# An embedding, two LSTM encoders, an LSTM decoder and a mixture of experts on one core: the encoder loops turn at another place, the embedding's low parts change engine, and the decoder's cell state lies in PSUM

## The chip, the core and the metric

The kernel runs on one core of a Trainium2 chip. The metric is the device time of one execution in microseconds: 1956.43 us before the change, the median of 3 runs (1955.35 to 1956.7). Five engines work in parallel, each through its own queue in program order: TensorE (PE, matmuls; its weight loads are listed as PEld), VectorE (DVE), ScalarE (ACT), GpSimd (POOL), and SyncE (SP), which here only starts DMAs. Engines wait for each other through semaphores. TensorE writes into PSUM, eight banks of 2 KB per partition; VectorE and ScalarE can read and write both PSUM and SBUF.

## The reference, cut to what matters

```python
def reference(x, ...):                       # x: 16 sequences of 512 token ids
    h = tok(x)                               # 9 neighbouring rows of the table per token, einsum with W: a 576 x 64 product, + b
    h = h + attn(layernorm(h))
    h = h + ffn(layernorm(h))                # top 2 of 6 experts, three layers each, width 64
    return h
def attn(x, ...):                            # hidden size 128, 512 steps
    h_fwd = lstm(x @ Wf + bf, Uf)            # last hidden state, first step to last
    h_bwd = lstm(x @ Wb + bb, Ub, reverse=True)
    latent = concatenate([h_fwd, h_bwd])
    dec = lstm(broadcast(latent, 512) @ Wd + bd, Ud, return_sequences=True)
    return dec @ Wo + bo
def step(h, c, xw):                          # of each LSTM
    i, f, g, o = split(xw + h @ U)
    c = sigmoid(f) * c + sigmoid(i) * tanh(g)
    h = sigmoid(o) * tanh(c)
```

## The kernel before, in words

The 16 sequences lie beside each other: a step of an LSTM works on tiles of 128 (hidden) x 16 (sequence). A float32 operand of a matmul is split into a float16 high part and a float16 low part (`hi`/`lo` of weights, `hhi`/`hlo` of the hidden state, `rT_hi`/`rT_lo` of embedding rows), and three products are added in PSUM.

**One step of one LSTM.** TensorE adds 12 products to the gates' pre-activations, which a seed matmul has filled with input and bias (`recur`, `seed_input`, L513): eight as soon as `hhi` is there, four once `hlo` is there. ScalarE takes the gates out of PSUM (`act_step`, L391 to L395: `gf`, `gi`, the tanh into `gfc`, `go`). VectorE multiplies f by the old cell state (`forget`, L842), and one scan writes i*g + f*c into `cs` (`cell`, L848; each element of `cs` is a pair, the second half being c). ScalarE takes tanh(c) into `tc` (`act_cell`, L399). VectorE makes the hidden state twice, float16 and float32 (`hidden`, L853 and L855), and later their difference (`low`, L860).

**The encoder.** Both directions run interleaved, forward (`d = 0`, names ending in f) and backward (names ending in b), so a step has two half-steps. A pair is a body of 8 steps, 16 half-steps. There are 64 pairs: a loop of 28, four written out, a loop of 32. In each half-step ScalarE runs gates, embedding work, tanh, and VectorE runs `forget`, the other direction's `low`, `cell`, embedding work, `hidden`. The loop turn of VectorE stands behind `hidden`, that of ScalarE behind the tanh, that of TensorE ahead of the forward product of a step.

**The embedding beside it.** The first half of the encoder also computes the embedding, two chunks of 128 tokens a pair, one from each end of the sequences, each in eight pieces `h` = 0 to 7 put into successive half-steps. GpSimd gathers 128 x 576 table rows by indirect DMA; TensorE transposes them into PSUM banks `pA` and `pB` in five pieces; ScalarE copies each piece out twice, in float32 (`rowsT`) and float16 (`rT_hi`), eight instructions a chunk (L418 to L429); GpSimd subtracts the two into `rT_lo`, 128 x 640 in one instruction (L298); TensorE multiplies by the split conv weights into `pB`; VectorE adds the bias into `hx` (L784) and normalizes (L789 to L810); GpSimd makes `h1 = hx + bo` (L302) and the power for 1/sqrt (L306). Six chunks are done ahead of the encoder, which is the ramp.

**Biases and decoder weights.** Biases of both encoders, of the decoder and of the third expert layer are loaded as rows on partitions 0, 32 and 64, split into three bfloat16 parts (VectorE in the ramp for the encoders, L821 to L837; GpSimd for the others), and enter PSUM by a matmul of `ones` with `bpart`. The decoder's weights are scaled and split on GpSimd after its last embedding work (`prep`, L356 to L367).

**The decoder.** One LSTM of 512 steps in 64 chunks of 8; each chunk also projects the chunk before it and runs its router and experts. Here a step's engines wait for each other in turn.

Of the kernel before, what the change touches and what calls it, by code (L numbers as in the profile page):

```python
# [38 lines left out]
BODY = 1  # L39
LEAD = 6  # L40
LEAST = -1.0e30


def tower(nc, ids, table, conv_w, conv_b, w_in, u_in, b_in, wd, ud, bd, wo, bo,
          r_w1, r_b1, r_w2, r_b2, e_w1, e_b1, e_w2, e_b2, e_w3, e_b3, out):
    with ExitStack() as ctx:
# [25 lines left out]
        bob = sb("bob", [P, D])  # L72
# [69 lines left out]
        pC, pD = z_igo[1]  # L142

# [8 lines left out]
        s_zero = sem("s_zero")  # L152
        s_scaled = sem("s_scaled")
# [67 lines left out]
        ENC_B, DEC_B, E3_B = (0, 1), 2, 3  # L221
        SMALL = 16 * 10
# [4 lines left out]
        def _(sp):  # L227
# [11 lines left out]
            sp.dma_start(raw[:, WDF, :], wd[0:H, :]).then_inc(s_lstm, 16)  # L239
            sp.dma_start(raw[:, WDB, :], wd[H:2 * H, :]).then_inc(s_lstm, 16)  # L240
            sp.dma_start(raw[:, WO, 0:D], wo).then_inc(s_lstm, 16)

            sp.wait_ge(s_zero, 2)
            for q in (0, 32, 64):
                for j, b in enumerate((b_in[0], b_in[1], bd)):
                    sp.dma_start(brow[q:q + 1, j, :], b.rearrange("(a n) -> a n", a=1)).then_inc(s_small, 16)
                sp.dma_start(brow[q:q + 1, E3_B, 0:NE * D], e_b3.rearrange("(a e) d -> a (e d)", a=1)).then_inc(s_small, 16)
            sp.wait_ge(s_const, 14)
# [19 lines left out]
        def _(pool):  # L268
# [22 lines left out]
            def embed(j, i, q, t, c, n):  # L291


                if c:
                    pool.wait_ge(e_evac, SEED * (j + 6))
                    if not isinstance(j, int) or j > -5:
                        pool.wait_ge(e_conv, SEED * (j + 5))
                    nc.gpsimd.tensor_tensor(rT_lo[:], rowsT[:], rT_hi[:, 1 - q, :], ALU.subtract).then_inc(e_split, SEED)  # L298
                if n:
                    chunk = i + 2 if q == 0 else NCH - 3 - i  # L300
                    wait_apart(e_hx, SEED * (j + 5))
                    nc.gpsimd.tensor_tensor(h1[:, bass.ds(chunk, 1), :].rearrange("p c d -> p (c d)"), hx[:], bob[:], ALU.add).then_inc(e_h1, SEED)  # L302
# [13 lines left out]
            def consts(k):  # L316
# [8 lines left out]
                if k == 2:  # L325
                    nc.gpsimd.memset(ebase[:], math.e).then_inc(s_const, 1)
                    nc.gpsimd.iota(iota[:], [[1, NPAD]], channel_multiplier=0, allow_small_or_imprecise_dtypes=True).then_inc(s_const, 1)
                    pool.wait_ge(s_const, 16)
                    nc.gpsimd.memset(fx[:, D:D + 1], 1.0).then_inc(s_const, 1)
                    pool.wait_ge(s_const, 17)  # L330
                    nc.gpsimd.memset(w1[D:D + 1, PAIRS, RH:RH + 1], 1.0).then_inc(s_const, 1)
                    pool.wait_ge(s_const, 18)
                    nc.gpsimd.memset(wr2[RH:RH + 1, NE:NPAD], LEAST).then_inc(s_const, 1)
                    pool.wait_ge(s_const, 19)

            for j in range(-LEAD, 0):
# [707 lines left out]
```

## Time and profile before

| What | us |
|---|---|
| median of 3 runs | 1956.43 |
| the profiled execution, its own time | 1957.23 |
| its span, first to last instruction | 1955.4 |
| TensorE busy (matmuls) | 1615.7 |
| VectorE busy | 1438.0 |
| ScalarE busy | 1108.2 |
| GpSimd busy | 387.2 |

The span is what the rows below are counted from; 1.8 us of the execution lie outside it. No engine is busy all the time, and busy shares are means over stages with different limits, so each stage has to be read by itself. TensorE's granted clock is 1.00 in every stage, its upper level, 2.4 GHz.

### The profile page before, as it was taken

How to read it: one execution, taken by the hardware profiler on the slowest of the kernel's cores; microseconds unless marked ns; L12 is line 12 of the kernel's file. 1: busy time of each engine (PE TensorE's matmuls, PEld its weight loads, DVE VectorE, ACT ScalarE, POOL GpSimd, SP SyncE). 2: the span in 40 equal slices, each digit the busy share in tenths (PEclk: the TensorE clock that was granted, in tenths of full speed). 3: DMA queues.
4: the chain of work that ended last, by engine and by line, in shares of the span. 5: the costliest groups of instructions: out<-in, count | busy, mean ns of one | idle time of the engine just before them, and what ended most of it. 6: DMA issues, size and time to landing. Idle time of an engine off the chain costs nothing.

```text
span 1955.4 us, 77899 instructions
## 1 busy us (share of the span) xinstructions
PE 1615.7 (83%) x25141; PEld 1305.2 (67%) x25141; DVE 1438.0 (74%) x9765; ACT 1108.2 (57%) x8906; POOL 387.2 (20%) x488
## 2 busy tenths in 40 slices
PE   4889888889868888888886888888888888888887
PEld 2777777777756666666665666666676766666665
DVE  5888888888876666666665777777777777777776
ACT  3677767777645555555554554545454555454544
POOL 5444444443340000000000111111111111111111
DMA  3111111111000000000000000000000000000000
GB/s 99 37 36 36 31 36 36 36 36 30 25 2 1 0 0 0 0 0 0 0 0 1 3 2 3 2 3 2 3 2 3 2 3 2 3 3 2 3 2 4
DMA packets 17616, 23.84 MB, mean 12 GB/s; under 512 B 12577, under 2 KB 12581, under 8 KB 17582
## 3 DMA queue, kind: packets, MB, share of 16 engines
q0 software_dynamic: 5120, 18.88, 3.4%
q1 hardware_dynamic: 12462, 4.54, 1.0%
q8 instruction: 17, 0.28, 0.1%
q14 instruction: 17, 0.14, 0.0%
HBM read 21.32 MB, written 2.10 MB: 12 GB/s over the span
## 4 chain that ended last, share of the span: by engine, by line
DVE 37%; PE 31%; ACT 22%; issue 9%; DVEq 0%; POOL 0%; ACTq 0%; POOLq 0%
PE z_igo_f L513 10%; DVE csf L848 8%; ACT tcf L399 7%; DVE hhif L853 6%; PE z_f_f L513 6%; DVE hhib L853 5%; DVE gfcf L842 5%; PE pB L513 5%; ACT gff L391 4%; ACT tcb L399 4%; PE z_igo_b L513 4%; DVE csb L848 3%; PE pA L584 2%; DVE h32b L855 2%; DVE h32f L855 2%
## 5 line engine op out<-in xcount | busy, mean ns | idle before, releaser
L399 ACT ACTIVATE tcf<-csf 128x16 f32<-128x16 f32 x1024 | 223.4, 218 | 348.3 <-DVE csf L848 345.4
L513 PEld LDWEIGHTS z_igo_f<-hhif,hi 128*128 128x128 f16 x3072 | 222.2, 105 | 286.7 <-DVE hhif L853 273.4
L513 PE MATMUL z_igo_f<-hhif,hi 128*128 128x16 f16 x3072 | 312.0, 182 | 109.7 <-DVE hhif L853 52.3
L391 ACT ACTIVATE gff<-z_f_f 128x16 f32<-128x16 f32 x1024 | 185.1, 181 | 280.6 <-PE z_f_f L513 267.3
L853 DVE SCALAR_TENSOR_TENSOR hhif<-gof,tcf 128x16 f16<-128x16 f32 x1024 | 181.4, 177 | 168.4 <-ACT tcf L399 133.2
L513 PE MATMUL z_igo_f<-hhif,lo 128*128 128x16 f16 x3072 | 288.5, 175 | 0.0
L842 DVE TENSOR_TENSOR gfcf<-gff,csf 128x16 f32<-128x16 f32 x1024 | 176.1, 172 | 150.1 <-ACT gff L391 143.8
L853 DVE SCALAR_TENSOR_TENSOR hhib<-gob,tcb 128x16 f16<-128x16 f32 x512 | 161.8, 316 | 115.5 <-ACT tcb L399 111.0
L848 DVE TENSOR_TENSOR_SCAN csf<-gif,gfcf 128x32 f32<-128x32 f32 x1024 | 227.5, 222 | 24.4
L513 PE MATMUL z_igo_f<-hlof,hi 128*128 128x16 f16 x3072 | 233.9, 175 | 0.0
L513 PE MATMUL z_igo_b<-hhib,hi 128*128 128x16 f16 x1536 | 155.5, 182 | 93.5 <-DVE hhib L853 58.6
L513 PEld LDWEIGHTS z_igo_f<-hhif,lo 128*128 128x128 f16 x3072 | 231.7, 109 | 0.0
L513 PEld LDWEIGHTS z_igo_b<-hhib,hi 128*128 128x128 f16 x1536 | 109.7, 104 | 172.8 <-DVE hhib L853 169.3
L513 PE MATMUL z_f_f<-hlof,hi 128*128 128x16 f16 x1024 | 198.3, 194 | 3.8 <-DVE hlof L860 2.8
L860 DVE TENSOR_TENSOR hlof<-h32f,hhif 128x16 f16<-128x16 f32 x1024 | 184.8, 180 | 17.5
L395 ACT ACTIVATE gof<-z_igo_f 128x16 f32<-128x16 f32 x1024 | 197.5, 193 | 0.0
L375 POOL TENSOR_TENSOR ex<-ebase,dl 128x8 f32<-128x8 f32 x64 | 105.4, 1647 | 455.7 <-DVE dl L926 455.7
L373 POOL TENSOR_TENSOR rstd<-ve,halfneg 128x1 f32<-128x1 f32 x64 | 34.9, 546 | 786.8 <-DVE ve L978 786.8
L393 ACT ACTIVATE gif<-z_igo_f 128x16 f32<-128x16 f32 x1024 | 188.5, 184 | 0.1
L399 ACT ACTIVATE tcb<-csb 128x16 f32<-128x16 f32 x512 | 111.2, 217 | 134.6 <-DVE csb L848 132.4
L394 ACT ACTIVATE gfcf<-z_igo_f 128x16 f32<-128x16 f32 x1024 | 185.0, 181 | 0.0
L513 PE MATMUL z_f_f<-hhif,hi 128*128 128x16 f16 x1024 | 178.5, 174 | 0.0
(216 smaller groups left out, 6298.3 us busy)
## 6 DMA issues: line engine op xcount, KB each, us to landing
out_h<-yout SPq DMA_DIRECT2D x64, 32.0 KB
rows<-in_table,idx_c POOLq DMA_INDIRECT x62, 3.5
raw<-in_L_attn_Wd SPq DMA_DIRECT2D x2, 256.0 KB, 6.6
raw<-in_L_attn_Uf SPq DMA_DIRECT2D x1, 256.0 KB, 4.0
raw<-in_L_attn_Ub SPq DMA_DIRECT2D x1, 256.0 KB, 4.6
raw<-in_L_attn_Ud SPq DMA_DIRECT2D x1, 256.0 KB, 5.7
raw<-in_L_attn_Wf SPq DMA_DIRECT2D x2, 128.0 KB, 6.8
raw<-in_L_attn_Wb SPq DMA_DIRECT2D x2, 128.0 KB, 6.7
```

The source lines that it names most:

```text
L375: nc.gpsimd.tensor_tensor(ex[:], ebase[:], dl[:], ALU.pow).then_inc(f_ex, 1)
L391: a.activation(gf[d][:], z_f[d][:, k * B:(k + 1) * B], ACT.Sigmoid, scale=1 / S).then_inc(af_, 1)
L393: a.activation(gi[d][:, :, 1], z[:, 0:B], ACT.Sigmoid, scale=1 / S)
L394: a.activation(gfc[d][:, :, 0], z[:, B:2 * B], ACT.Tanh, scale=1 / S).then_inc(ai_, 1)
L395: a.activation(go[d][:], z[:, 2 * B:3 * B], ACT.Sigmoid, scale=1 / S).then_inc(ao_, 1)
L399: nc.scalar.activation(tc[d][:], cs[d][:, :, 1], ACT.Tanh).then_inc(at_, 1)
L513: return nc.tensor.matmul(o, l, r, start=start, stop=True, skip_group_check=True)
L842: v.tensor_tensor(gfc[d][:, :, 1], gf[d][:], cs[d][:, :, 1], ALU.mult).then_inc(dp_, 1)
L848: v.tensor_tensor_scan(cs[d][:].rearrange("p b k -> p (b k)"), gi[d][:].rearrange("p b k -> p (b k)"), gfc[d][:].rearrange("p b k -> p (b ...
L853: v.scalar_tensor_tensor(out=hhi[d][:, s, :], in0=go[d][:], scalar=HS, in1=tc[d][:], op0=ALU.mult, op1=ALU.mult).then_inc(dhi_, 1)
L855: v.scalar_tensor_tensor(out=h32[d][:], in0=go[d][:], scalar=HS, in1=tc[d][:], op0=ALU.mult, op1=ALU.mult).then_inc(dh_, 1)
L860: v.tensor_tensor(hlo[d][:, s, :], h32[d][:], hhi[d][:, s, :], ALU.subtract).then_inc(dlo_, 1)
```

## The change

The change has five parts.

1. **Low parts of the embedding rows on VectorE.** ScalarE copies each transposed piece once, as float16, in three instructions a chunk. VectorE makes the low part straight from PSUM, in four instructions a chunk (`low_rows`: 64x128, 128x128, 128x128, 128x256), placed in pieces 3, 5, 6 and 7. ScalarE gets the copy of `hx` into `h1` (piece 1) and the float16 cast of the normalized row (piece 7), and `bo` moves into a matmul of the decoder's projection. GpSimd keeps the gather and the power.
2. **The loops rotated.** VectorE's body begins with `hidden` and ends with the first `forget`, `low`, `cell` and embedding piece of the next pair; ScalarE's body begins with the tanh and ends with the next pair's first gates. What stands ahead of the first `hidden` is done once ahead of the loop. The order within a half-step is the same.
3. **Biases as columns.** They are loaded as 128 x 12 columns, split there, and turned into three rows by 12 matmuls with an identity and three copies on ScalarE.
4. **Decoder weights.** They are split in the last pair of the first half: a copy on ScalarE and a subtraction on VectorE for each of 13 pieces, one a half-step, in place of the work on GpSimd. The decoder's bias is added by VectorE when the constant pre-activation is read out.
5. **The decoder's cell state in PSUM.** `c_dec` is 32 columns of the bank `z_f[1]`, which the decoder doesn't use otherwise; scan, `forget` and tanh use it in place of `cs`.

```diff
+        c_dec = z_f[1][:, 0:2 * B].rearrange("p (b k) -> p b k", k=2)
 # GpSimd, embed
-                if c:
-                    pool.wait_ge(e_evac, SEED * (j + 6))
-                    nc.gpsimd.tensor_tensor(rT_lo[:], rowsT[:], rT_hi[:, 1 - q, :], ALU.subtract).then_inc(e_split, SEED)
                 if n:
-                    wait_apart(e_hx, SEED * (j + 5))
-                    nc.gpsimd.tensor_tensor(h1[:, bass.ds(chunk, 1), :]..., hx[:], bob[:], ALU.add).then_inc(e_h1, SEED)
 # ScalarE
-        def act_cell(d, at_, dc_, n):
+        def act_cell(d, c_, at_, dc_, n):
             nc.scalar.wait_ge(dc_, n)
-            nc.scalar.activation(tc[d][:], cs[d][:, :, 1], ACT.Tanh).then_inc(at_, 1)
+            nc.scalar.activation(tc[d][:], c_[:, :, 1], ACT.Tanh).then_inc(at_, 1)
                     if h == 5:
                         act.wait_ge(e_tr, c + SEED * 7)
-                        nc.scalar.activation(rowsT[:, 0:2 * P], pA[:, 0:2 * P], ACT.Copy, scale=SX)
-                        nc.scalar.activation(rT_hi[:, q, 0:P], pA[:, 0:P], ACT.Copy, scale=SX)
+                        nc.scalar.activation(rT_hi[:, q, 0:2 * P], pA[:, 0:2 * P], ACT.Copy, scale=SX).then_inc(e_hi, SEED // 2)
                     if h == 6:
-                        nc.scalar.activation(rT_hi[:, q, P:3 * P], pA[:, P:3 * P], ACT.Copy, scale=SX)
-                        nc.scalar.activation(rowsT[:, 2 * P:3 * P], pA[:, 2 * P:3 * P], ACT.Copy, scale=SX)
+                        act.wait_ge(e_lo, c + SEED * 6 + SEED // 2)
+                        nc.scalar.activation(rT_hi[:, q, 2 * P:4 * P], pA[:, 2 * P:4 * P], ACT.Copy, scale=SX).then_inc(e_hi, SEED // 2)
+                if n:
+                    if h == 1:
+                        act.wait_ge(e_hx, c + SEED * 5)
+                        nc.scalar.activation(h1...[:, bass.ds(col, D)], hx[:], ACT.Copy).then_inc(e_h1, SEED)
+            def pair(i, t, n, x, prep=False, last=False):
+                for k in range(2 * STEPS):
+                    s, d = divmod(k, 2)
+                    embed(2 * (s % SEED) + d, i, s // SEED, t, n, x[s // SEED])
+                    if prep:
+                        dec_hi(k)
+                    act_cell(d, cs[d], at[d], dc[d], i + s + 1)
+                    if not last or k < 2 * STEPS - 1:
+                        gates(i, k + 1)
 # TensorE, decoder, s == 0
+                            mm(pA[:, 0:D], ones[0:PARTS, :], bpart[:, BO_COL:BO_COL + D], start=True)
 # VectorE
+            def low_rows(q, cols, src, rows_k, done_, by):
+                v.scalar_tensor_tensor(out=rT_lo[0:rows_k, q, cols], in0=src, scalar=SX, in1=rT_hi[0:rows_k, q, cols],
+                                       op0=ALU.mult, op1=ALU.subtract).then_inc(done_, by)
                 if h == 0:
+                    if x:
+                        dve.wait_ge(e_xnhi, c - SEED)
+                        v.tensor_tensor(xn[:, D:2 * D], xn32[:], xn[:, 0:D], ALU.subtract).then_inc(e_xn, SEED)
+                if t:
+                    if h == 5:
+                        dve.wait_ge(e_hi, c + SEED + SEED // 2)
+                        low_rows(q, slice(0, P), pA[:, 0:P], P, e_lo, SEED // 2)
+                    if h == 6:
+                        dve.wait_ge(e_hi, c + 2 * SEED)
+                        low_rows(q, slice(P, 2 * P), pA[:, P:2 * P], P, e_lo, SEED // 2)
+                    if h == 7:
+                        low_rows(q, slice(2 * P, 4 * P), pA[:, 2 * P:4 * P], P, e_split, SEED)
+            def front(i, k, t, norm, x, prep=False):
+                s, d = divmod(k, 2)
+                forget(d, cs[d][:], af[d], dp[d], n)
+                low(...)
+                cell(d, cs[d][:], dp[d], ai[d], dc[d], n)
+                embed(2 * (s % SEED) + d, i, s // SEED, True, t, norm, x[s // SEED])
+                if prep:
+                    dec_lo(k)
+            def pair(i, now, after):
+                for k in range(2 * STEPS):
+                    hidden(d, s, at[d], dhi[d], dh[d], i + s + 1)
+                    if k < 2 * STEPS - 1:
+                        front(i, k + 1, *now)
+                    elif after:
+                        front(i + STEPS, 0, *after)
 # VectorE, decoder
-                        forget(0, daf, ddp, n)
-                        cell(0, ddp, dai, ddc, n)
+                        forget(0, c_dec, daf, ddp, n)
+                        cell(0, c_dec, ddp, dai, ddc, n)
```

How the order moves is shown at three places. The first is ScalarE at the turn of the first encoder loop, before; `gfcb`, `gob` are the backward gates, `tcb` is the backward tanh, the last two rows are the turn.

```order
L394 ACTIVATE gfcb<-z_igo_b 128x16
L395 ACTIVATE gob<-z_igo_b 128x16
L428 ACTIVATE rowsT<-pA 128x128
L429 ACTIVATE rT_hi<-pA 128x128
L399 ACTIVATE tcb<-csb 128x16 [waits dc_b]
L455 REGISTER_ALU
L455 COMPARE_AND_BRANCH
```

The same place of ScalarE now, where `xn` is the cast of the normalized row:

```order
L401 ACTIVATE xn<-xn 128x64 [waits e_xn32]
L371 ACTIVATE tcb<-csb 128x16 [waits dc_b]
L362 REGISTER_ALU
L363 ACTIVATE gff<-z_f_f 128x16 [waits zf_f]
L365 ACTIVATE gif<-z_igo_f 128x16 [waits zi_f]
L366 ACTIVATE gfcf<-z_igo_f 128x16
L367 ACTIVATE gof<-z_igo_f 128x16
L445 REGISTER_ALU
L445 COMPARE_AND_BRANCH
```

The turn stood between a tanh and the next gates; it now stands between gates and the tanh that waits for VectorE's scan. The second place is VectorE at the turn of the same loop, before (`hhib` and `h32b` are the backward hidden state, `csb` is the scan, which is printed as a scalar_tensor_tensor):

```order
L848 SCALAR_TENSOR_TENSOR csb<-gib,gfcb 128x32 [waits ai_b,dp_b]
L810 TENSOR_TENSOR xn<-xn 128x64
L853 SCALAR_TENSOR_TENSOR hhib<-gob,tcb 128x16 [waits at_b]
L855 SCALAR_TENSOR_TENSOR h32b<-gob,tcb 128x16
L878 REGISTER_ALU
L878 COMPARE_AND_BRANCH
```

And VectorE at that turn now:

```order
L841 TENSOR_TENSOR gfcf<-gff,csf 128x16 [waits af_f]
L859 TENSOR_TENSOR hlob<-h32b,hhib 128x16 [waits dh_b]
L847 SCALAR_TENSOR_TENSOR csf<-gif,gfcf 128x32 [waits ai_f,dp_f]
L792 TENSOR_TENSOR xn<-xn 128x64 [waits e_xnhi]
L797 SCALAR_TENSOR_TENSOR hx<-pB,convb 128x64 [waits e_h1,e_conv]
L899 REGISTER_ALU
L899 COMPARE_AND_BRANCH
```

VectorE's turn stood between `hidden` and `forget`; it now stands behind the first embedding piece, ahead of the `hidden` that waits for the tanh. The third place is VectorE in pieces 5 and 6 of a chunk, before (`xn` is the normalized row and its cast):

```order
L848 SCALAR_TENSOR_TENSOR csb<-gib,gfcb 128x32 [waits ai_b,dp_b]
L800 TENSOR_SCALAR xn<-hx,mv,rstd 128x64 [waits e_rstd]
L853 SCALAR_TENSOR_TENSOR hhib<-gob,tcb 128x16 [waits at_b]
L855 SCALAR_TENSOR_TENSOR h32b<-gob,tcb 128x16
L841 REGISTER_ALU
L842 TENSOR_TENSOR gfcf<-gff,csf 128x16 [waits af_f]
L860 TENSOR_TENSOR hlob<-h32b,hhib 128x16 [waits dh_b]
L848 SCALAR_TENSOR_TENSOR csf<-gif,gfcf 128x32 [waits ai_f,dp_f]
L803 REGISTER_ALU
L806 CAST xn<-xn 128x64 [waits e_xnT]
```

And pieces 5 and 6 now:

```order
L847 SCALAR_TENSOR_TENSOR csb<-gib,gfcb 128x32 [waits ai_b,dp_b]
L820 REGISTER_ALU
L782 SCALAR_TENSOR_TENSOR rT_lo<-pA,rT_hi 128x128 [waits e_hi]
L852 SCALAR_TENSOR_TENSOR hhib<-gob,tcb 128x16 [waits at_b]
L854 SCALAR_TENSOR_TENSOR h32b<-gob,tcb 128x16
L840 REGISTER_ALU
L841 TENSOR_TENSOR gfcf<-gff,csf 128x16 [waits af_f]
L859 TENSOR_TENSOR hlob<-h32b,hhib 128x16 [waits dh_b]
L847 SCALAR_TENSOR_TENSOR csf<-gif,gfcf 128x32 [waits ai_f,dp_f]
L782 SCALAR_TENSOR_TENSOR rT_lo<-pA,rT_hi 128x128 [waits e_hi]
L852 SCALAR_TENSOR_TENSOR hhif<-gof,tcf 128x16 [waits at_f]
```

The normalization has moved one piece earlier and its cast to ScalarE; in their place stand subtractions from PSUM that wait for ScalarE's copy in the same half-step, with the hidden state queued behind them.

## Rows read from the trace of the kernel before

**Rows 1.** Busy time by stage: from:to us, length, engines with counts, clock, DMA, GB/s.

```profile
0.00:45.50 45.50, 16.26 (x161) 11.88 (x161) 23.97 (x62) 16.56 (x68) 26.63 (x51) 1.00 0.39 107
45.50:549.10 503.60, 447.42 (x8436) 365.00 (x8434) 418.31 (x2819) 353.72 (x2927) 204.74 (x295) 1.00 0.12 33
549.10:586.00 36.90, 24.58 (x484) 18.77 (x481) 27.86 (x160) 17.35 (x163) 15.53 (x15) 1.00 0.01 2
586.00:1050.50 464.50, 384.65 (x7654) 298.78 (x7653) 313.31 (x2558) 275.75 (x2555) 0.00 (x0) 1.00 0.00 0
1050.50:1955.40 904.90, 742.77 (x8416) 610.81 (x8416) 654.61 (x4166) 444.78 (x3200) 140.35 (x128) 1.00 0.01 2
```

**Rows 2.** Timeline of VectorE: start, duration, engine, line, instruction, [idle before <-releaser].

```profile
301.55 0.18 DVE L853 SCALAR_TENSOR_TENSOR hhif<-gof,tcf 128x16 f16<-128x16 f32 x1 [0.28 <-ACT tcf L399]
...
302.07 0.29 DVE L800 TENSOR_SCALAR xn<-hx,mv,rstd 128x64 f32<-128x64 f32 x1
302.44 0.17 DVE L853 SCALAR_TENSOR_TENSOR hhib<-gob,tcb 128x16 f16<-128x16 f32 x1
...
304.21 1.30 DVE L853 SCALAR_TENSOR_TENSOR hhib<-gob,tcb 128x16 f16<-128x16 f32 x1 [0.17 <-ACT tcb L399]
...
312.55 1.40 DVE L853 SCALAR_TENSOR_TENSOR hhib<-gob,tcb 128x16 f16<-128x16 f32 x1 [0.17 <-ACT tcb L399]
```

**Rows 3.** Timeline of GpSimd in the same stretch.

```profile
304.09 1.38 POOL L298 TENSOR_TENSOR rT_lo<-rowsT,rT_hi 128x640 f16<-128x640 f32 x1 [0.98 <-ACT rT_hi L429]
312.53 1.38 POOL L298 TENSOR_TENSOR rT_lo<-rowsT,rT_hi 128x640 f16<-128x640 f32 x1 [1.07 <-ACT rT_hi L429]
```

**Rows 4.** Timeline of VectorE: first hidden state of the last written-out pair, and of the next.

```profile
571.79 0.18 DVE L853 SCALAR_TENSOR_TENSOR hhif<-gof,tcf 128x16 f16<-128x16 f32 x1 [0.28 <-ACT tcf L399]
586.02 0.18 DVE L853 SCALAR_TENSOR_TENSOR hhif<-gof,tcf 128x16 f16<-128x16 f32 x1 [0.28 <-ACT tcf L399]
```

**Rows 5.** Timeline of ScalarE at a turn of the second encoder loop.

```profile
802.59 0.22 ACT L399 ACTIVATE tcb<-csb 128x16 f32<-128x16 f32 x1 [0.35 <-DVE csb L848]
802.97 0.18 ACT L391 ACTIVATE gff<-z_f_f 128x16 f32<-128x16 f32 x1 [0.16 <-issue]
```

**Rows 6.** Timeline of VectorE at the same turn.

```profile
802.93 0.17 DVE L855 SCALAR_TENSOR_TENSOR h32b<-gob,tcb 128x16 f32<-128x16 f32 x1
803.31 0.18 DVE L842 TENSOR_TENSOR gfcf<-gff,csf 128x16 f32<-128x16 f32 x1 [0.21 <-ACT gff L391]
```

**Rows 7.** Groups by line and shape: count | busy us, mean ns | idle before, releaser.

```profile
L855 DVE SCALAR_TENSOR_TENSOR h32f<-gof,tcf 128x16 f32<-128x16 f32 x1024 | 172.8, 169 | 0.0
L784 DVE SCALAR_TENSOR_TENSOR hx<-pB,convb 128x64 f32<-128x64 f32 x64 | 14.2, 223 | 9.3 <-PE pB L513 9.3
L425 ACT ACTIVATE rT_hi<-pA 128x256 f16<-128x256 f32 x64 | 25.8, 404 | 0.0
L399 ACT ACTIVATE tcf<-csf 128x16 f32<-128x16 f32 x1024 | 223.4, 218 | 348.3 <-DVE csf L848 345.4
L391 ACT ACTIVATE gff<-z_f_f 128x16 f32<-128x16 f32 x1024 | 185.1, 181 | 280.6 <-PE z_f_f L513 267.3 <-issue 5.0
L956 DVE MAX8 p<-pr 128x8 f32<-128x8 f32 x64 | 10.9, 170 | 1.0 <-issue 0.3
L984 DVE MAX8 m<-pA 128x8 f32<-128x8 f32 x64 | 10.5, 163 | 1.9 <-PE pA L513 1.9
L513 PE MATMUL pA<-lo,hhif 128*128 128x64 f16 x64 | 15.5, 242 | 0.0
```

**Rows 8.** Chain that ended last, in the ramp: start, us, what.

```profile
31.67 2.03 issue
...
38.67 2.27 DVE bp_mid L833
...
43.02 0.66 PE z_igo_f L513 x9
```

**Rows 9.** Timeline of GpSimd: the last instruction of its preparation for the decoder.

```profile
563.60 2.11 POOL L367 TENSOR_TENSOR bpart<-brest,bp_mid 1x1024 bf16<-1x1024 f32 x1
```

**Rows 10.** Timeline of one decoder step: ScalarE's tanh, then VectorE.

```profile
1504.26 0.21 ACT L399 ACTIVATE tcf<-csf 128x16 f32<-128x16 f32 x1 [0.28 <-DVE csf L848]
1504.00 0.23 DVE L848 TENSOR_TENSOR_SCAN csf<-gif,gfcf 128x32 f32<-128x32 f32 x1
1504.51 0.18 DVE L853 SCALAR_TENSOR_TENSOR hhif<-gof,tcf 128x16 f16<-128x16 f32 x1
```

More of the change, by code:

```diff
@@ new lines, in _ @@
+            gates(0, 0)
+            with act.Fori(0, T // 2 - 4 * STEPS, STEPS) as i:
+                pair(i, True, True, (True, True))
+            pair(T // 2 - 4 * STEPS, True, True, (True, True))
+            pair(T // 2 - 3 * STEPS, False, True, (True, True))
+            pair(T // 2 - 2 * STEPS, False, False, (True, False))
+            pair(T // 2 - STEPS, False, False, (False, False), prep=True)
+            with act.Fori(T // 2, T - STEPS, STEPS) as i:
+                pair(i, False, False, (False, False))
@@ L466, in relu1 @@
+            pair(T - STEPS, False, False, (False, False), last=True)
             def relu1(i, j):
@@ L637, in _ @@
                     seed_input(d, g, 0, P if d == 0 else NCH * P + SEED * B)
-            with pe.Fori(0, (NCH // 2 - 4) // BODY) as i:
-                for k in range(BODY):
-                    pair(BODY * i + k, True, (True, True), (True, True))
+            with pe.Fori(0, NCH // 2 - 4) as i:
+                pair(i, True, (True, True), (True, True))
             pair(NCH // 2 - 4, True, (True, True), (True, True))
@@ L644, in _ @@
             pair(NCH // 2 - 1, False, (False, False), (False, False))
-            with pe.Fori(NCH // 2 // BODY, NCH // BODY) as i:
-                for k in range(BODY):
-                    pair(BODY * i + k, False, (False, False), (False, False))
-            pe.wait_ge(s_prep2, PREP2)
+            with pe.Fori(NCH // 2, NCH) as i:
+                pair(i, False, (False, False), (False, False))
+            pe.wait_ge(s_prep2, len(DEC_PIECES))
             for d in range(2):
@@ L787, in embed @@
+                if h == 1 and n:
                     if not steps:
@@ new lines, in _ @@
+            for j in range(-LEAD, 0):
+                for h in range(8):
+                    embed(h, j // 2 * STEPS, j % 2, False, True, j >= -4, j >= -3)
+                if j >= -4:
+                    k = (UF, UB, WF, WB)[j + 4]
+                    dve.wait_ge(s_whi, j + 5)
+                    prep(v.scalar_tensor_tensor(out=lo[:, k, :], in0=raw[:, k, :], scalar=S / HS if k in (UF, UB) else S, in1=hi[:, k, :],
+                                                op0=ALU.mult, op1=ALU.subtract), False)
@@ L886, in _ @@
+            tail = [FULL, (False, True, (True, True)), (False, False, (True, False)), NONE + (True,), NONE]
+            for k in range(4):
+                pair(T // 2 - (4 - k) * STEPS, tail[k], tail[k + 1])
+            with dve.Fori(T // 2, T - STEPS, STEPS) as i:
+                pair(i, NONE, NONE)
+            pair(T - STEPS, NONE, None)
             dve.wait_ge(e_h1, SEED * NCH)
-            dve.wait_ge(s_const, 19)
+            dve.wait_ge(s_const, 17)
             low(1, STEPS - 1, dh[1], dlo[1], T + 1)
```

349 lines of the change are left out of this document (157 added, 192 removed).

## The prediction, made before the result was known

> **What bounds the kernel now.** I read the busy times by stage first [rows 1], since each stage has its own limit. The clock is 1.00 in all of them, so nothing here is a matter of clock. The reader is to see five stages: a ramp of 45.5 us, 30 pairs with embedding work in 503.6 (16.79 a pair), two pairs in 36.9, 32 pairs in 464.5 (14.52 a pair), and the decoder in 904.9 for 512 steps (1.767 a step). The pairs do the same recurrence everywhere, so what a pair takes above the barest one is what stands in the way.
>
> The barest pair is the last written-out one: from its first hidden state to the next pair's it is 586.02 - 571.79 = 14.23 us [rows 4], 0.889 for a half-step. At both ends VectorE has idled 0.28 for ScalarE's tanh. The tanh in turn stands idle for VectorE's scan (345.4 of 348.3 us [rows 7]). So a half-step is VectorE and ScalarE passing one dependency back and forth, and each has slack just ahead of its wait: VectorE 0.28, ScalarE 0.35 [rows 5]. Work that lies in that slack costs nothing until it is longer.
>
> In the embedding stage the timeline of VectorE [rows 2] shows two hidden states a pair of 1.30 and 1.40 us where the usual one is 0.18. Each begins beside GpSimd's subtraction `rT_lo` of 1.38 and ends about with it [rows 3]. The two excesses are 1.12 + 1.22 = 2.34 us a pair, nearly all of 16.79 - 14.23 = 2.56. The third is the turn: in the second loop 14.52 - 14.23 = 0.29 a pair, with 0.16 of issue ahead of ScalarE's next gates [rows 5] and 0.21 of idle ahead of VectorE's `forget` [rows 6].
>
> **The change part by part.** *Embedding stage.* GpSimd's subtraction goes, and with it 2.34 us a pair. VectorE gets four low parts a chunk, eight a pair. Their price isn't in the trace; the nearest rows are the same operation at 16 elements, 169 ns, and from PSUM at 64, 223 ns [rows 7]. That is 54/48 = 1.1 ns an element, so as estimates 128 elements take 0.295 and 256 take 0.44, and a pair's eight 2 x (3 x 0.295 + 0.44) = 2.65 us. The slack of a pair is 16 x 0.28 = 4.5. A single instruction of 0.29 already stands in such a slot: the normalization at 302.07, and from the hidden state before to the one behind is 302.44 - 301.55 = 0.89, an ordinary half-step [rows 2]. So I cost them at nothing, hidden by the wait for the tanh. Some wait for ScalarE's copy in the same half-step, with the hidden state queued behind. The copy is 0.404 [rows 7] and stands ahead of the tanh on ScalarE's queue, as two copies a piece did before; the hidden state needs that later tanh anyway. ScalarE's new cast and `h1` copy (64 wide) are smaller than the copies it loses. What remains above 14.23 is VectorE's turn, which now has an embedding instruction ahead of it in the same slack: 0.2 (its 0.21 now), and some 0.07 for the tight pieces. That makes 14.50 a pair, 435.0 for 30, so -68.6. Bounds: all hidden, 14.23 and -76.7; all eight exposed in full, 14.23 + 2.65 = 16.88, and nothing gained (+2.7).
>
> *Ramp.* The chain [rows 8] waits 2.03 of issue in the embedding's part, where GpSimd takes part in each chunk, and then runs through VectorE's splitting of the biases, from 38.67 to the first product of the encoder at 43.02, 4.35. The columns make this splitting short and early. What is late next is the embedding itself. I take both, -6.4. At worst the stall stays and the twelve matmuls stand in full, 12 x 0.242 [rows 7] = 2.9, so -1.5; at best the whole stretch from the stall goes, 43.02 - 31.67 = 11.4.
>
> *The two pairs between the loops.* They take 36.9 with GpSimd's preparation of the decoder beside them, which runs until 563.60 + 2.11 [rows 9], and the pair after it is the bare one of 14.23. Without it two pairs are 28.6 with the pieces of the split hidden (a subtraction each of about 0.29 like the one just priced, a copy shorter than 0.404). That is -8.3; with all 13 subtractions exposed, 3.8 less.
>
> *Second loop.* Both turns now lie ahead of a wait: ScalarE's 0.16 of issue ahead of the tanh, which idles 0.35, VectorE's 0.21 ahead of the hidden state, which idles 0.28. Both fit, so the 0.29 goes: 32 x 0.29 = -9.3; at the other end, nothing.
>
> *Decoder.* A step is a chain: scan, 0.28 until the tanh begins, tanh, hidden state [rows 10], products, gates. The tanh out of SBUF takes 218 ns; the gate out of PSUM, same shape, 181 [rows 7]. Reading c from PSUM then gives 37 ns a step. VectorE's `forget` now reads PSUM. Its nearest rows: the same small MAX8 takes 170 from SBUF and 163 from PSUM, so 7 less; `hx` from PSUM takes 54 more than the 16-wide operation, which is width and source together, so 54 at most [rows 7]. I take +7, near the first pair, since only the source differs there. A scan that writes PSUM is shown nowhere; by the same rows -7 to +54, and I take 0. Net -37 + 7 = -30 ns, 512 x 0.030 = -15.4; bounds (-51 and +71 ns) -26 to +36. The new `bo` matmul, 64 x 0.242 = 15.5 us, I cost at nothing: TensorE waits for the hidden state in each step. Its cover gone, it costs up to that.
>
> Of the price of a source in PSUM there is a rule as well. The Trainium skill, "VectorE: DVE Perf Modes", section "The TRN2 errata — SBUF-src ops pay a fixed extra latency per instruction", gives VectorE 58 cycles fixed from SBUF and 120 from PSUM at 0.96 GHz, and ScalarE 224 and 172 the other way round. For `forget` that is, as an estimate, 65 ns more, and the step would be slower by 65 - 37 = 28 ns, +14 us where I have -15.4. For ScalarE the trace agrees in sign (218 and 181); for VectorE the two MAX8 rows speak against it.
>
> **Sum.** -68.6 - 6.4 - 8.3 - 9.3 - 15.4 = -108.0. The profiled execution took 1957.2 (span 1955.4 and 1.8 outside), so 1849.2; the median shown is 0.8 lower: 1848.
>
> **Rivals.** *A: the low parts that wait are late.* Four of the eight a pair wait for a copy of the same half-step (pieces 5 and 6 of two chunks). If each holds VectorE's queue for the copy's 0.404, a pair gets 1.6 longer, +48 and 1896; by half, 1872. For it: the hidden state is behind them in the queue. Against it: the tanh it needs is behind the same copy on ScalarE.
>
> *B: PSUM is dear for VectorE.* If `forget` and the scan each lose what the tanh gains, 37 ns, the step is 37 slower: +19 in place of -15.4, 1883. For it: nothing shows a scan writing PSUM. Against it: the MAX8 rows. By the page it would be 1878.
>
> *C: better.* Nothing exposed in the embedding stage (-8 more), the decoder at -26 and the ramp at its best: 1824.
>
> *D, slower than before: the low parts add up.* If each holds the queue for its mean 0.33 and half the copy, 0.20, eight take 4.24 and a pair 18.47, 50 us over 30 pairs above now, against 39.4 gained elsewhere: 1967. It decides from (16.79 + 39.4/30 - 14.23)/8 = 0.48 us a low part. Against it: the 0.29 of the normalization cost nothing.
>
> *E: the turns are not hidden,* because instruction issue and not the wait is what they cost; the rotation then does nothing in the second loop, 1857.
>
> **How the numbers follow.** The forecast, 1830 to 1865, gets 0.55; A 0.18, B 0.14, C 0.06, D 0.04, E 0.03. The range takes in B, most of A and part of C: 1826 to 1895. A difference of 0.2%, about 4 us, is what a measurement can tell here. All cases but D are faster by far more: faster 0.95, same 0.01, slower 0.04.
>
> **What would show it.** Hidden states of 0.18 everywhere in the embedding stage and a pair there of about 14.5; if lows are exposed, VectorE's hidden state follows its low part without an idle, and those half-steps are above 0.89. A pair of the second loop at 14.23. The encoder's first product near 36.6. In the decoder a tanh of about 181, `forget` and scan near their 0.18 and 0.23 [rows 6, 10], and a step 30 ns shorter; a scan or `forget` 37 or more longer would be B. The forecast is wrong if a pair of the embedding stage is above 15 or the decoder stage above 905.

## The result, and the profile after

The changed kernel takes 1907.86 us, the median of 4 runs (1907.73 to 1909.55), against 1955.89 for the kernel before: a ratio of 0.9757, 95% interval 0.9745 to 0.9769. It is faster by 48 us. The forecast was 1848, range 1826 to 1895: the direction holds, the size doesn't, and the time lies outside the range.

The busy times by stage show where the 60 us are missing. The stages are those of [rows 1], with the columns: from:to us, length, busy us of PE, PEld, DVE, ACT and POOL with counts, granted clock, DMA share, GB/s.

```profile
0.00:39.05 39.05, 19.18 (x169) 13.29 (x169) 17.81 (x76) 13.82 (x43) 15.21 (x40) 1.00 0.43 123
39.05:512.90 473.85, 473.85 (x8438) 402.39 (x8435) 412.05 (x2991) 370.83 (x2756) 99.50 (x172) 1.00 0.12 35
512.90:541.30 28.40, 28.37 (x482) 22.41 (x481) 21.89 (x173) 19.75 (x176) 0.00 (x0) 1.00 0.01 3
541.30:995.50 454.20, 452.95 (x7653) 357.30 (x7652) 309.94 (x2558) 272.56 (x2555) 0.00 (x0) 1.00 0.00 0
995.50:1907.60 912.10, 765.92 (x8476) 608.07 (x8476) 652.00 (x4166) 429.98 (x3200) 140.32 (x128) 1.00 0.01 2
```

| Stage | forecast, us | measured, us |
|---|---|---|
| ramp | -6.4 | 39.05 - 45.50 = -6.5 |
| 30 pairs with embedding | -68.6 | 473.85 - 503.60 = -29.8 |
| two pairs | -8.3 | 28.40 - 36.90 = -8.5 |
| 32 pairs | -9.3 | 454.20 - 464.50 = -10.3 |
| decoder | -15.4 | 912.10 - 904.90 = +7.2 |

Three terms came out within 1 us. Two didn't: the embedding stage gave 39 us less, the decoder 23 us less. In the embedding stage TensorE is now busy in all of the 473.85 us, where it had idle time before [rows 1]. In the loop of 32 pairs it is busy for 452.95, 68 more than before, with no more instructions and in less time. So the same number of matmuls has become longer; in the second loop something covers it, in the embedding stage nothing does.

The chain of waits over one pair of the embedding stage, summed by line, says which engine sets its pace:

```profile
by line: PE z_igo_f L502 29.1%; PE z_igo_b L502 25.6%; PE pA L573 13.3%; PE pB L502 11.4%; PE z_f_f L502 8.9%; PE z_f_b L502 8.8%; PE pB L570 2.7%; PE pB L563 1.3%
```

It is TensorE from end to end. The ping-pong between VectorE and ScalarE, on which the whole forecast rested, is no longer on the chain there. Next, TensorE's own rows in that pair: start, duration, line, out<-in, rows x columns of the stationary operand.

```profile
203.64 0.24 PE L502 MATMUL pB<-cw_hi,rT_lo 128*128 128x64 f16 x1
203.81 0.23 PE L502 MATMUL pB<-cw_hi,rT_hi 64*128 64x64 f16 x1
203.86 0.24 PE L502 MATMUL pB<-cw_lo,rT_hi 64*128 64x64 f16 x1
203.91 0.24 PE L502 MATMUL pB<-cw_hi,rT_lo 64*128 64x64 f16 x1
204.08 0.20 PE L502 MATMUL z_igo_f<-hhif,hi 128*128 128x16 f16 x1
...
204.35 0.23 PE L502 MATMUL z_igo_f<-hlof,hi 128*128 128x16 f16 x3
204.51 0.23 PE L502 MATMUL z_f_b<-ones,bpart 3*128 3x64 bf16 x1
204.67 0.23 PE L502 MATMUL z_f_b<-xT,hi 128*128 x1
204.71 0.24 PE L502 MATMUL z_f_b<-xT,lo 128*128 x1
```

Read the starts, not the durations, since matmuls overlap. Two products of 64 columns and equal rows start 0.04 to 0.05 apart (204.67 and 204.71; 203.81, 203.86, 203.91). A row with x3 merges three products: its 0.23 are three of 0.17 that start 0.03 apart, so the last one starts at 204.40. Wherever the number of rows changes, from 128 to 64 or 3 or back, there are 0.16 to 0.17 (203.64 to 203.81, 203.91 to 204.08, 204.51 to 204.67), or 0.11 behind products of 16 columns (204.40 to 204.51). The change turned the bias tile from 128 rows, of which three were used, into a tile of three rows, and so the bias matmul of every seed into such a change of rows and back. There is one seed in each half-step. The trace of before holds the same price, in the one place where rows changed there; these are its rows of TensorE at a convolution:

```profile
219.11 0.24 PE L513 MATMUL pB<-cw_lo,rT_hi 128*128 128x64 f16 x1
219.16 0.24 PE L513 MATMUL pB<-cw_hi,rT_lo 128*128 128x64 f16 x1
219.34 0.23 PE L513 MATMUL pB<-cw_hi,rT_hi 64*128 64x64 f16 x1
219.38 0.24 PE L513 MATMUL pB<-cw_lo,rT_hi 64*128 64x64 f16 x1
219.44 0.24 PE L513 MATMUL pB<-cw_hi,rT_lo 64*128 64x64 f16 x1
219.61 0.20 PE L513 MATMUL z_igo_f<-hhif,hi 128*128 128x16 f16 x1
```

0.05 from 219.11 to 219.16, then 0.18, and 0.17 at the end. It was there to be read before the change ran.

### The profile page after: what moved, and what is told of

Same layout as the page of the kernel before. It is cut to its first block, busy times and chain, and to the rows that moved or that the text cites. A ratio compares the mean times of both kernels' runs of the same rounds, so it can differ in the third digit from the quotient of the medians.

```text
span 1907.6 us, 78486 instructions
## 1 busy us (share of the span) xinstructions
PE 1740.3 (91%) x25213; PEld 1403.5 (74%) x25213; DVE 1413.7 (74%) x9964; ACT 1106.9 (58%) x8726; POOL 255.0 (13%) x340
## 4 chain that ended last, share of the span: by engine, by line
PE 34%; issue 28%; DVE 22%; ACT 8%; POOL 7%; DMA 0%; POOLq 0%; DVEq 0%; ACTq 0%
PE z_igo_b L502 10%; PE z_igo_f L502 9%; POOL ex L347 6%; ACT tcf L371 4%; DVE hhif L852 4%; PE pA L573 3%; DVE csb L847 3%; DVE csf L847 3%; ACT tcb L371 3%; PE z_f_f L502 3%; PE pB L502 3%; DVE h32b L854 2%; PE z_f_b L502 2%; DVE gfcf L841 2%; POOL rstd L345 2%
## 5 line engine op out<-in xcount | busy, mean ns | idle before, releaser
L502 PEld LDWEIGHTS z_igo_f<-hhif,hi 128*128 128x128 f16 x3072 | 242.8, 108 | 171.6 <-DVE hhif L852 135.3
L502 PEld LDWEIGHTS z_igo_f<-hhif,lo 128*128 128x128 f16 x3072 | 237.5, 111 | 9.4
L841 DVE TENSOR_TENSOR gfcf<-gff,z_f_b 128x16 f32<-128x16 f32 x512 | 88.1, 172 | 160.2 <-ACT gff L363 153.6
L859 DVE TENSOR_TENSOR hlof<-h32f,hhif 128x16 f16<-128x16 f32 x1024 | 178.9, 175 | 17.4
L502 PE MATMUL z_f_f<-hlof,hi 128*128 128x16 f16 x1024 | 191.4, 187 | 0.0
L371 ACT ACTIVATE tcf<-csf 128x16 f32<-128x16 f32 x512 | 110.8, 216 | 137.8 <-DVE csf L847 136.5
L502 PE MATMUL z_f_f<-hhif,lo 128*128 128x16 f16 x1024 | 178.2, 174 | 0.0
L371 ACT ACTIVATE tcf<-z_f_b 128x16 f32<-128x16 f32 x512 | 96.2, 188 | 131.5 <-DVE z_f_b L847 131.5
L854 DVE SCALAR_TENSOR_TENSOR h32f<-gof,tcf 128x16 f32<-128x16 f32 x1024 | 171.6, 168 | 0.0
L502 PEld LDWEIGHTS z_igo_f<-hlof,hi 128*128 128x128 f16 x3072 | 169.7, 107 | 0.0
```

The costliest lines, as they stand in the source:

```text
L371: nc.scalar.activation(tc[d][:], c_[:, :, 1], ACT.Tanh).then_inc(at_, 1)
L502: return nc.tensor.matmul(o, l, r, start=start, stop=True, skip_group_check=True)
L841: v.tensor_tensor(gfc[d][:, :, 1], gf[d][:], c_[:, :, 1], ALU.mult).then_inc(dp_, 1)
L854: v.scalar_tensor_tensor(out=h32[d][:], in0=go[d][:], scalar=HS, in1=tc[d][:], op0=ALU.mult, op1=ALU.mult).then_inc(dh_, 1)
L859: v.tensor_tensor(hlo[d][:, s, :], h32[d][:], hhi[d][:, s, :], ALU.subtract).then_inc(dlo_, 1)
```

## The experiments

Theory T: a matmul of 3 rows costs TensorE some 0.2 us more than one of 128, and that makes TensorE the bound of the embedding stage. The rival is A of the prediction, the low parts that hold VectorE's queue, in two forms: by their duration, or by their wait for ScalarE's copy.

**Bias matmuls of 128 rows again.** The tile has its zero rows back; all else is the change.

```diff
-        bpart = sb("bpart", [PARTS, NB * P], BF16)
+        bpart = sb("bpart", [P, NB * P], BF16)     # zeroed once on VectorE
-            mm(z, bpart[:, (4 * d + r) * H:...], ones[0:PARTS, 0:SEED * B], start=r in (0, 3))
+            mm(z, bpart[:, (4 * d + r) * H:...], ones[0:P, 0:SEED * B], start=r in (0, 3))
 # and so for bo and the third expert layer
```

> The changed kernel, with the bias parts in a tile of 128 rows (three used, the rest zero) and 128 rows of ones, so that the bias matmuls of the encoder seeds, of bo and of the third expert layer again have 128 rows; nothing else differs. Theory T, matmuls of 3 rows cost TensorE about 0.2 us more each (a seed begins 0.16 behind the product before it and the next product 0.16 behind the seed, 0.08 and 0.03 before the change) and TensorE is what bounds the embedding stage: a pair there falls from 15.83 to 14.5 to 14.9 (28 to 40 us over 30 pairs), the second loop stays at 14.20, a decoder chunk falls from 13.97 by 0.2 to 0.3 (13 to 19 us); 1850 to 1868 in all. Rival A of the prediction, low parts that hold VectorE's queue: no change in the embedding stage, 15.83 a pair; 1890 to 1908.

Measured: 1850.25 us, ratio to the kernel before 0.9456 (0.9440 to 0.9472), 58 us faster than the change as it was. Three of its stages:

```profile
37.85:475.30 437.45, 435.01 (x8436) 365.40 (x8434) 396.46 (x2992) 337.58 (x2757) 99.51 (x172) 1.00 0.14 38
...
503.75:958.55 454.80, 381.76 (x7653) 298.88 (x7650) 310.40 (x2558) 273.39 (x2556) 0.00 (x0) 1.00 0.00 0
958.55:1847.10 888.55, 740.96 (x8476) 611.44 (x8476) 645.91 (x4166) 428.51 (x3200) 140.30 (x128) 1.00 0.01 2
```

The embedding stage falls from 473.85 to 437.45, the decoder from 912.10 to 888.55. The second loop keeps its time (454.20 and 454.80) although TensorE is busy 71 us less in it: there the same price is covered by the wait for the hidden state. TensorE's rows at a seed of this kernel, and then its weight loads (PEld) at a seed of the change and of this kernel:

```profile
190.19 0.23 PE L504 MATMUL z_igo_f<-hlof,hi 128*128 128x16 f16 x3
190.27 0.21 PE L504 MATMUL z_f_b<-ones,bpart 128*128 128x64 bf16 x1
190.30 0.24 PE L504 MATMUL z_f_b<-xT,hi 128*128 x1
```

```profile
203.14 0.16 PEld L502 LDWEIGHTS z_igo_b<-hlob,hi 128*128 128x128 f16 x3
203.32 0.10 PEld L502 LDWEIGHTS z_f_f<-ones,bpart 3*128 3x128 bf16 x1
203.49 0.10 PEld L502 LDWEIGHTS z_f_f<-xT,hi 128*128 128x128 f16 x1
203.50 0.11 PEld L502 LDWEIGHTS z_f_f<-xT,lo 128*128 128x128 f16 x1
```

```profile
189.18 0.17 PEld L504 LDWEIGHTS z_igo_b<-hlob,hi 128*128 128x128 f16 x3
189.27 0.10 PEld L504 LDWEIGHTS z_f_f<-ones,bpart 128*128 128x128 bf16 x1
189.30 0.10 PEld L504 LDWEIGHTS z_f_f<-xT,hi 128*128 128x128 f16 x1
```

With 128 rows the seed starts 0.03 behind the last of the three products (190.25), and the next product 0.03 behind the seed; with three rows it was 0.11 and 0.16. (The expectation counts from the first of the three, so its 0.16 and 0.08 ahead of the seed are both 0.05 too long; the difference is the same.) That is 0.21 us a seed, 3.4 a pair, of which 15.83 - 14.60 = 1.23 shows in a pair of the embedding stage. The weight loads show the same pause: between equal rows a load starts 0.03 after the one before; into the seed of three rows it starts some 0.13 after the last of the three loads, which starts at 203.20, and out of it 0.16 after the seed's (203.32 to 203.49). The Trainium skill, "TensorEngine Tiling (Array Packing)", section "Key Properties", says that a change of the tiling mode drains TensorE. The loads' starts agree with such a pause, 0.13 and 0.16 at the two changes; that a tile of few rows is run in another mode is not itself shown by a run here.

**The same price put into the kernel before.**

```diff
-            mm(z, bpart[:, ENC_B[d], cols], ones[:, 0:SEED * B], start=r in (0, 3))
+            mm(z, bpart[0:3, ENC_B[d], cols], ones[0:3, 0:SEED * B], start=r in (0, 3))
```

> The kernel before, with the encoder's seed matmuls cut to 3 rows of ones and bias (the rows of the middle and low bias parts are left out, so the bias is less precise); nothing else differs. Theory T: the same 0.2 us a seed in the old order of work. In the half-steps with embedding work on TensorE (ten of 16) some 0.05 to 0.1 each is exposed, the two stalled half-steps hide it in the 0.9 that TensorE idles there: a pair of the embedding stage from 16.82 to 17.2 to 17.6, 12 to 24 us in all; nothing in the second loop. Rival A: no change, 1956.

Measured: 1978.61 against 1957.28, ratio 1.0108 (1.0091 to 1.0125), 21 us slower. A pair of the embedding stage goes from 16.82 to 17.45, the second loop stays at 14.52. The three rows by themselves cost time in the old order too; there GpSimd's two stalls a pair hide part of it (the stalled half-steps grow by 0.08 and by nothing).

**Low parts of 16 columns.** In the change as it was:

```diff
+                cols = slice(cols.start, cols.start + 16)
-                v.scalar_tensor_tensor(out=rT_lo[0:rows_k, q, cols], in0=src, ...
+                v.scalar_tensor_tensor(out=rT_lo[0:rows_k, q, cols], in0=src[:, 0:16], ...
```

> The changed kernel with each of VectorE's eight low parts a pair cut to 16 columns (the rest of the embedding rows' low part is left zero, less precise), waits unchanged. Theory T: TensorE is the bound, so 15.83 a pair falls by no more than 0.2, 1902 to 1908. Rival by duration (the low parts' 0.28 to 0.40 us are exposed): a pair falls by 0.8 to 1.5 to near 14.5, 1863 to 1884. Rival A in its own form (it is the wait for ScalarE's copy): no change either, so this run tells the duration from the rest, and the run with 128 rows tells A from T.

Measured: 1909.23, ratio 0.9754 (0.9738 to 0.9771); a pair stays at 15.83. The chain over such a pair is TensorE alone, as before the cut:

```profile
by line: PE z_igo_f L503 28.4%; PE z_igo_b L503 25.8%; PE pA L574 13.5%; PE pB L503 11.5%; PE z_f_f L503 9.0%; PE z_f_b L503 8.9%; PE pB L571 2.7%; PE pB L564 1.3%
```

So the duration of the low parts is not the cause. The run with 128 rows kept their waits and lost the time, and there the half-steps of the pieces that wait, 5 and 6, last the bare 0.89, so the waits aren't either. A falls in both forms.

**The decoder's cell state in SBUF.** In the change as it was:

```diff
-        c_dec = z_f[1][:, 0:2 * B].rearrange("p (b k) -> p b k", k=2)
+        c_dec = cs[0][:]
```

> The changed kernel with the decoder's cell state back in SBUF, nothing else. If reading c from PSUM is what shortened an ordinary decoder step from 1.705 to 1.68: steps go back to 1.705, 512 x 0.025 = 13 us more, about 1921, the tanh back from 188 to 216 ns. Rival: the step got shorter by something else of the change (the order of work, no prep on GpSimd) and the cell state is neutral: 1908.

Measured: 1922.08, ratio 0.9819 (0.9803 to 0.9835), 14 us slower than the change (12 by the two ratios, since the kernel before took 1.4 us longer beside this run); an ordinary step is 1.71 again. The cell state in PSUM does what was forecast for it.

The experiments from here on change the kernel with 128-row bias matmuls (1850.25 us, 14.60 a pair).

**The convolution's 64-row products padded to 128.**

```diff
-                        rows_k = D if m == NK - 1 else P
+                        rows_k = P      # rows 64 to 127 of both operands zeroed once
```

> The kernel with 128-row bias matmuls, and the convolution's three products of 64 rows a chunk padded with zeros to 128 rows (same result); nothing else. Theory T generalised, each change between a matmul of fewer rows and one of 128 costs TensorE 0.1 us or more: the two half-steps that hold these products, now 1.02 and 1.12, come nearer to 0.89, a pair from 14.60 to 14.25 to 14.40, 6 to 10 us less, 1840 to 1844. Rival, only the 3-row form is slow, a 64-row one is not: 14.60 a pair and 1850.

Measured: 1847.43, ratio 0.9439 (0.9423 to 0.9455), against 0.9456 without the padding; the intervals overlap, so the times alone don't separate the two. The half-steps of a pair do, read from the starts of VectorE's `hhi` (us; the 13 left out take 0.89 each in the two lower rows, and 0.89 to 1.01 in the change, where the price lies in most half-steps):

```
                      8th half-step   9th    16th    pair
change                1.25            0.89   1.40    15.83
128-row bias          1.02            0.89   1.12    14.60
and 64-row padded     0.89            0.94   1.10    14.50
```

The 8th comes down to the bare 0.89, the 16th doesn't: 0.2 over the bare one, with VectorE's turn in it, which the forecast had priced at 0.2. The chain of the kernel with 128-row biases has that turn (L902, DVEq is VectorE's sequencer):

```profile
198.41 0.06 DVEq L902
198.47 0.23 issue
198.70 0.04 DVEq L902
198.74 0.05 issue
198.80 0.17 DVE hhif L855
```

The tanh that this hidden state needs had ended at 198.55. Both shapes of few rows cost, so T holds beyond three rows, but its number for this run (14.25 to 14.40) was too low, since it gave the whole excess of the 16th half-step to the matmuls.

**Low parts of 16 columns, with 128-row bias matmuls.** The edit is that of the earlier run.

> The kernel with 128-row bias matmuls and VectorE's eight low parts a pair cut to 16 columns, waits unchanged (the rest of the low part is left zero, less precise). The prediction's step, the low parts lie in VectorE's wait for the tanh: no change, 14.6 a pair and 1848 to 1850. Rival, with TensorE out of the way they are the next bound: a pair down to 14.3 to 14.4, 6 to 9 us less.

Measured: 1844.80, ratio 0.9423 (0.9407 to 0.9439); a pair 14.48, so 0.12 less. It lies between both expectations. The 8th half-step goes from 1.02 to 0.90 here too. The low parts are hidden but for that half-step, where the 256-wide one and the 64-row products lie in one chain; 0.12 x 30 = 3.6 us is what they cost. That is their duration and not rival A's wait, since the 256-wide one is not among the four that wait; rival D, low parts that add up, falls with it. The forecast had 0.07 a pair for such tight pieces.

**64 rows, and 96.**

```diff
-            mm(z, bpart[:, ...], ones[0:P, 0:SEED * B], ...)        # encoder seeds
+            mm(z, bpart[0:64, ...], ones[0:64, 0:SEED * B], ...)
-                            mm(pA[:, 0:D], ones[0:P, :], bpart[:, BO_COL:BO_COL + D], start=True)
+                            mm(pA[:, 0:D], ones[0:96, :], bpart[0:96, BO_COL:BO_COL + D], start=True)
 # the third expert layer's bias with 96 rows too
```

> The kernel with 128-row bias matmuls, but the encoder's seeds with 64 rows and the decoder's two bias matmuls with 96 rows (same result, more or fewer zero rows). If the cost belongs to every matmul of fewer than 128 rows: the embedding stage back at 15.8 a pair and the decoder chunk back at 13.97, about 1908. If it belongs to rows that fit half the array or less: 15.8 a pair but 13.58 a chunk, about 1885. If to very few rows alone: 14.6 and 13.58, 1850.

Measured: 1890.29, ratio 0.9656 (0.9640 to 0.9672). A pair of the embedding stage is 15.93, a decoder chunk of 8 steps 13.60. The expectation's 1885 for this pattern is 5 too low. TensorE at a seed with 64 rows:

```profile
200.89 0.23 PE L504 MATMUL z_igo_b<-hlob,hi 128*128 128x16 f16 x3
201.05 0.23 PE L504 MATMUL z_igo_f<-ones,bpart 64*128 64x64 bf16 x1
201.21 0.24 PE L504 MATMUL z_igo_f<-xT,hi 128*128 x1
```

64 rows cost as three do, 0.11 from the last of the three products (200.94) and 0.16; a pair takes even 0.10 more than with three, for a reason that stays open. 96 rows cost nothing. The same page of the Trainium skill, section "Available Configurations", lists 128 rows without row tiling, and row tilings of 64 and of 32 rows. This run agrees: 64 rows pay, with 15.93 a pair, and 96 go as 128, with 13.60 a chunk.

**ScalarE's encoder loops turned back.** Its gates stand again at the start of a body, so the turn lies between a tanh and the next gates; VectorE's loops stay rotated.

```diff
                 for k in range(2 * STEPS):
+                    gates(i, k)
                     embed(...)
                     act_cell(d, cs[d], at[d], dc[d], i + s + 1)
-                    if not last or k < 2 * STEPS - 1:
-                        gates(i, k + 1)
-            gates(0, 0)
```

> The kernel with 128-row bias matmuls and ScalarE's two encoder loops turned back to where they turned before (between a tanh and the next gates); VectorE's stay rotated. If ScalarE's turn was what the 0.29 us of a turn consisted of (its 0.16 us of issue ahead of the gates, and the forget that waits for them): a pair of the second loop from 14.22 to 14.4 to 14.5, 10 to 17 us more over 58 turns, 1860 to 1867. Rival, VectorE's turn alone was exposed and ScalarE's hidden: 14.22 and 1850.

Measured: 1861.19, ratio 0.9508 (0.9492 to 0.9523), 11 us slower. A pair of the second loop goes from 14.22 to 14.42, one of the embedding stage from 14.60 to 14.80. Of the 0.3 us of a turn ScalarE's place is worth 0.20; the rest would be VectorE's, which wasn't turned back alone, so its share in the second loop is not shown.

## Why the prediction was wrong

**The step that failed** is the embedding stage's term, -68.6, which measured -29.8. It took a half-step for VectorE and ScalarE passing one dependency back and forth, asked whether the low parts fit into VectorE's wait, and had no term for the bias matmuls, which the change gives fewer rows. The text before it said of the biases that they become three rows, and the diff showed `ones[0:PARTS, :]`; the prediction followed the biases in the ramp, where they are prepared, and not in the half-steps, where they are used. In its place the runs showed 0.21 us more on TensorE for each seed, which made TensorE the bound of the stage: 15.83 a pair, against 14.60 with 128 rows. With it goes a second error, of method: I took the bound from the barest pair and checked the slack of VectorE and ScalarE in the embedding stage, not TensorE's. TensorE's 447.42 of 503.60 in [rows 1] were there, and once GpSimd's stalls are gone the pair is 2.3 us shorter with the same work on TensorE. The forecast named the sign by which it would fall, a pair above 15 or a decoder stage above 905; both came (15.83, 912.10), but none of the rivals had this cause. Two of its other signs mislead here: hidden states of 0.18 came everywhere in the stage, and half-steps above 0.89 came too, which it would have put down to the low parts.

**The `bo` matmul** is the second step that failed: it was put at nothing because TensorE waits in each step, and the decoder's term, -15.4, measured +7.2. The wait exists, but in step 0 of a chunk it is short: behind the step's products stand the projection and the third expert layer's bias and first product, and the `bo` matmul and the expert bias have three rows there, which makes four changes of rows in one step. TensorE in that step, in the change and with 128 rows:

```profile
1277.05 0.32 PE L502 MATMUL z_igo_f<-zc_hi,ident 128*128 128x192 f16 x1
1277.31 0.23 PE L502 MATMUL pA<-bpart,ones 3*128 3x64 bf16 x1
1277.47 0.23 PE L502 MATMUL pA<-hi,hhif 128*128 128x64 f16 x1
...
1277.74 0.50 PE L502 MATMUL z_igo_b<-bpart,ones 3*128 3x384 bf16 x1
1278.16 0.80 PE L502 MATMUL z_igo_b<-w,g 128*128 128x128 f32 x2
1278.75 0.22 PE L502 MATMUL z_igo_f<-hhif,hi 128*128 128x16 f16 x1
```

```profile
1233.46 0.32 PE L504 MATMUL z_igo_f<-zc_hi,ident 128*128 128x192 f16 x1
1233.58 0.26 PE L504 MATMUL pA<-bpart,ones 128*128 128x64 bf16 x1
...
1234.11 0.64 PE L504 MATMUL z_igo_b<-w,g 128*128 128x128 f32 x2
1234.73 0.19 PE L504 MATMUL z_igo_f<-hhif,hi 128*128 128x16 f16 x1
```

From the seed to the expert product it is 1.11 against 0.65. VectorE wrote the hidden state from 1278.08 to 1278.25, and TensorE took it up at 1278.75:

```profile
1278.08 0.17 DVE L852 SCALAR_TENSOR_TENSOR hhif<-gof,tcf 128x16 f16<-128x16 f32 x1
```

That first step is 2.07 us long in the change and 1.68 with 128 rows; 0.39 x 64 chunks is 25, and the stage differs by 23.6. With 128 rows the `bo` matmul is covered, as the forecast had it.

**Embedding stage.** Forecast 14.50 a pair. With the rows put back it is 14.60, with the 64-row products padded 14.50. GpSimd's stalls went with its subtraction. The low parts' estimates were 0.295 and 0.44; the groups of the change have 0.291 and 0.399, and three more groups give the decoder's (count | busy us, mean ns | idle before):

```profile
L782 DVE SCALAR_TENSOR_TENSOR rT_lo<-pA,rT_hi 128x128 f16<-128x128 f32 x128 | 37.3, 291 | 19.0 <-ACT rT_hi L393 3.5 <-ACT rT_hi L390 0.9
L782 DVE SCALAR_TENSOR_TENSOR rT_lo<-pA,rT_hi 128x256 f16<-128x256 f32 x64 | 25.5, 399 | 0.0
L371 ACT ACTIVATE tcf<-z_f_b 128x16 f32<-128x16 f32 x512 | 96.2, 188 | 131.5 <-DVE z_f_b L847 131.5
L841 DVE TENSOR_TENSOR gfcf<-gff,z_f_b 128x16 f32<-128x16 f32 x512 | 88.1, 172 | 160.2 <-ACT gff L363 153.6
L847 DVE TENSOR_TENSOR_SCAN z_f_b<-gif,gfcf 128x32 f32<-128x32 f32 x512 | 119.1, 233 | 27.9
```

**Decoder's cell state.** The tanh went from 218 to 188, 30 less where 37 was taken. `forget` reads PSUM in 172, as from SBUF in the encoder, where +7 was taken. The scan into PSUM takes 233, and 225 where the cell state is in SBUF, +8 where 0 was taken. Together that is 8 - 30 = -22 ns where -30 was taken, and an ordinary step went from 1.705 to 1.68. With 128 rows the stage is still 16.4 us shorter, 1 more than forecast. The rest is luck: the first step of a chunk fell from 1.79 to 1.68, some 5 us over 64 chunks beyond what the cell state gives, which no term of the forecast held and whose cause no run isolates. Rival B, PSUM dear for VectorE, falls: 8 ns, not 37 each. The rule that was weighed, 65 ns more for `forget` as an estimate by the Trainium skill, "VectorE: DVE Perf Modes", section "The TRN2 errata", isn't borne out by this trace, with 172 from either source; the MAX8 rows [rows 7] pointed the right way.

**Two pairs and second loop** came out as their steps said: -8.5 and -10.3. **The ramp**'s -6.5 against -6.4 is in part luck. TensorE's first product of the encoder starts at 35.14, where the forecast had 36.6, and then the seeds of three rows take 1.4 of it back: to the first hidden state it is 3.94, against 2.51 before and with 128 rows, where the ramp gives -7.65. Rival E, turns that aren't hidden, falls with the second loop's 14.20 and with ScalarE's loops turned back.

With the missing term taken out of the kernel, its stages are 37.85, 437.45, 28.45, 454.80 and 888.55, a span shorter by 108.3 us; the forecast's sum was 108.0. That the two sums agree so closely is luck: the embedding stage gives 2.4 less than its term, the ramp 1.3, the decoder 1.0 and the second loop 0.4 more. But no term is off by more than that, so the terms on the list were sized well, and the list was not complete.

The fastest kernel here that does the whole computation is the change with 128-row bias matmuls, at 1850.25, or with the convolution padded as well, at 1847.43: 3% faster than the change as it was.

## What to carry to other kernels

A matmul's price is not only its columns: look at the rows of its neighbours in TensorE's queue, and read the starts. A tile of few rows that is put between full ones costs two changes, here 0.21 us together; filling it up to 128 with zero rows cost nothing here. And when a stall is to be removed, ask each engine in turn whether its work still fits into the shorter period, those that were idle in the stall first.

## What the runs showed of the hardware

A change of rows costs TensorE 0.11 to 0.17 us from start to start where equal rows take 0.03 to 0.05; three rows cost as 64 do (15.83 and 15.93 a pair), and 96 cost as 128 (13.60 and 13.59 a chunk).

The profiled execution of the run with the cell state in SBUF has a granted clock of 0.77 in the ramp and of 0.50 in every stage behind it, the lower level, 1.2 GHz, yet it took 1922.24 us, and three others of the same kernel at 1.00 took 1921.74 to 1922.17. Its embedding stage:

```profile
39.00:500.00 461.00, 461.00 (x8217) 391.92 (x8214) 402.31 (x2915) 362.33 (x2679) 98.39 (x170) 0.50 0.13 36
```

A pair there takes 15.83 us, as in the change at 1.00, although TensorE is the bound of that stage. The profiled executions of the run with the padded convolution, of that with low parts of 16 columns and 128-row biases, and of that with 64 and 96 rows are recorded at 0.50 too, and their pairs and half-steps are compared above with executions at 1.00. For each of these kernels the executions at the two levels lie within 1.5 us of each other (1846.88 to 1848.32, 1844.02 to 1845.14, 1889.75 to 1891.08). What the recorded level stands for in such an execution stays open.
